# Shift rows in two transfers per head group, and the first key stacks of layer 1 spilled sooner

## What was changed

The shift rows of a head group go out in two transfers of two heads each, where they went in four of one head. Beside layer 1's first two batches, projections, splits and spills move forward in their engines' orders: for the first batch by one block on the engines and by two stores on SyncE; for the second by one step (two for some of the pieces), with SyncE spilling its keys ahead of stacking its queries.

```diff
-    SHIFT_DMAS = 4
+    SHIFT_DMAS = 2
...
-                for n in range(HG):
-                    dst = Qs[q][0][64 * (n % 2) + KROWS:64 * (n % 2) + SROWS] if ph is outer else \
-                        Qs[q][n % 2][SHIFT_ROW:SHIFT_ROW + 2]
-                    sp.dma_start(dst[:, 2 * g + n // 2, :], shift[g % 2][n::HG, :]).then_inc(rows_shifted(ph, g), 16)
+                for n in range(2):
+                    dst = Qs[q][0][64 * n + KROWS:64 * n + SROWS] if ph is outer else Qs[q][n][SHIFT_ROW:SHIFT_ROW + 2]
+                    sp.dma_start(dst[:, 2 * g:2 * g + 2, :], shift[g % 2][n::2, :]).then_inc(rows_shifted(ph, g), 16)
...
-                        next_ready("stack_q", i, q, cur, nxt)
-                        next_ready("spill_k", i, q, cur, nxt)
+                        if ph is layer[1] and i == NB:
+                            next_ready("spill_k", i, q, cur, nxt)
+                            next_ready("stack_q", i, q, cur, nxt)
+                        else:
+                            next_ready("stack_q", i, q, cur, nxt)
+                            next_ready("spill_k", i, q, cur, nxt)
                         if cur and ph is not outer:
                             shift_rows(ph, i, q, 2)
                         next_ready("stack_k", i, q, cur, nxt)
...                                              # SyncE, beside the expert blocks
                 store_block(j)
-                if j == NBLK - 2:
+                if j == NBLK - 4:
                     ready1("spill_q", NB, 0)
-                if j == NBLK - 1:
+                if j == NBLK - 3:
                     ready1("spill_k", NB, 0)
...                                              # GpSimd, layer 1's first batch: splits for the second
-                    for at_, piece in ((9, ("q", 0)), (9, ("q", 1)), (10, ("q", 2)), (11, ("k", 0)), (11, ("k", 1)), (12, ("k", 2))):
+                    for at_, piece in ((8, ("q", 0)), (8, ("q", 1)), (9, ("q", 2)), (9, ("k", 0)), (10, ("k", 1)), (10, ("k", 2))):
...                                              # ScalarE, the same batch
-                                if n == 0 and k == (10 if late else 5):
+                                if n == 0 and k == (9 if late else 5):
                                     next_ready("k_full", i, q, cur, nxt)
-                                if n == 1 and k == (10 if late else 5):
+                                if n == 1 and k == (9 if late else 5):
                                     next_ready("k_high", i, q, cur, nxt)
...                                              # ScalarE, beside the expert blocks
                 if j == NBLK - 3:
                     ready1("q_full", NB, 0)
                     ready1("q_high", NB, 0)
-                if j == NBLK - 2:
                     ready1("k_full", NB, 0)
                     ready1("k_high", NB, 0)
-                if j == NBLK - 1:
+                if j == NBLK - 2:
                     ready1("v", NB, 0)
...                                              # TensorE, layer 1's first batch
-                            if k == (9 if late else 4):
+                            if k == (8 if late else 4):
                                 next_ready("k", i, q, cur, nxt)
...                                              # TensorE, beside the expert blocks
                 if j == NBLK - 3:
-                    ready1("q", NB, 0)
+                    ready1("k", NB, 0)
                 if j == NBLK - 2:
-                    ready1("k", NB, 0)
-                if j == NBLK - 1:
                     ready1("v", NB, 0)
...
                 if j + 1 < NBLK:
                     blk_T(j + 1)
+                if j == NBLK - 3:
+                    ready1("q", NB, 0)
                 if j:
                     blk_down(j - 1)
```

## The program it belongs to

```python
mod = (silu(c) @ wmod).reshape(8, 6, 1, 128);  sa, ca, ga, sb, cb, gb = mod[:, 0], ..., mod[:, 5]
h = layernorm(x) * (1 + ca) + sa
x = x + ga * attn_outer(h)        # 16 heads of 8 channels; t = xh @ (tril @ tril.T); softmax(t . xh / sqrt(8)) @ V; out @ Wo.T
h = layernorm(x) * (1 + cb) + sb
for l in range(2):                # two causal transformer layers
    h = h + attn_l(LN(h))         # 16 heads of 8 channels, q, k, v projections with biases, causal softmax
    g = LN(h)
    # l = 0: every token goes to its 2 best of 8 experts; l = 1: every batch goes to the 2 best of 8
    h = h + sum_of_two_experts(gelu(g @ w1 + b1) @ w2 + b2)
out = x + gb * h
```

## Baseline

| | |
|---|---|
| time, median of 3 runs (lowest, highest) | 1678.66 us (1666.13 to 1680.38) |
| the profiled execution: time, span | 1660.54 us, 1659.0 us |
| busy in the span: PE, DVE, ACT, POOL | 83%, 69%, 57%, 45% |
| mean granted clock of TensorE, as a share of full speed | 0.93 |
| PE busy in 1083 to 1104 us (21 us), and DMA share there | 0.34 us, 0.85 |
| PE busy in 1148 to 1161 us (13 us), and DMA share there | 0.27 us, 0.76 |
| PE and DVE busy in 1161 to 1500 us (339 us) | 296.21 us, 292.52 us |
| PE's waits for stacked keys in 450 to 880 us, layer 0's attention | 8.1 us in 6, longest 2.6 |
| shift-row transfers: number, size | 384 of 2.0 KB |

### Profiler output for the unedited kernel

One profiled execution on the slowest core, in us unless ns is written; L12 is line 12 of the kernel. 1 busy time (PEld: TensorE's weight loads), 2 busy tenths in 40 slices (PEclk: granted clock), 3 DMA queues, 4 the chain that ended last, 5 costly groups with the idle time before them and its releaser, 6 DMA issues. The chain is left out here.

```text
span 1659.0 us, 34784 instructions
## 1 busy us (share of the span) xinstructions
PE 1385.0 (83%) x9761; PEld 711.0 (43%) x9825; DVE 1152.2 (69%) x3991; ACT 938.4 (57%) x2082; POOL 754.3 (45%) x910
## 2 busy tenths in 40 slices
PE   4589988998976898988897799935888888996996
PEld 2123322333322444444444699812344444443675
DVE  4589989999926889899894111136888988881343
ACT  1177777777752666666665455504565666664432
POOL 5222323323324457777756331455576765433122
PEclk8599999999985999999999899957999999997998
DMA  3734333444221323333321344444223443302331
GB/s 80 206 109 128 78 109 90 116 121 116 63 79 25 73 61 86 90 88 73 63 53 37 115 145 140 125 105 93 68 55 71 97 92 84 85 22 72 96 102 37
DMA packets 94273, 147.12 MB, mean 89 GB/s; under 512 B 15559, under 2 KB 79262, under 8 KB 89182
## 3 DMA queue, kind: packets, MB, share of 16 engines
q1 hardware_dynamic: 85774, 105.19, 27.2%
q0 software_dynamic: 8320, 39.86, 7.6%
HBM read 93.45 MB, written 69.86 MB: 98 GB/s over the span
## 5 line engine op out<-in xcount | busy, mean ns | idle before, releaser
L1092 ACT ACTIVATE work<-bank 128x512 f32<-128x512 f32 (+3 forms) x1536 | 676.8, 495 | 402.2 <-PE bank L1954 376.3
L1939 PE MATMUL bank<-stacks 48*128 48x512 bf16 (+4 forms) x1536 | 469.6, 343 | 128.4 <-DMA stacks<-k_parts_dram 64.2
L1540 DVE CUSTOM_DVE_ANT_0 bank<-bank,mask_q 128x512 f32<-128x512 f32 (+3 forms) x1024 | 480.6, 510 | 106.1 <-PE bank L1939 99.8
L1954 PE MATMUL bank<-stacks 50*128 50x512 bf16 (+4 forms) x1472 | 426.2, 332 | 29.0 <-ACT work L1092 20.8
L1543 DVE TENSOR_REDUCE row_max<-bank 128x1 f32<-128x512 f32 x512 | 324.0, 681 | 46.8 <-PE bank L1939 43.8
L1969 PE MATMUL bank<-work,Vt 128*32 128x512 f32 (+3 forms) x3072 | 332.9, 505 | 17.1 <-ACT av_sb L1098 13.1
L848 POOL TENSOR_SCALAR_AFFINE_SELECT work<-work 128x512 f32<-128x512 f32 x256 | 163.1, 637 | 274.9 <-ACT work L1092 274.2
L1954 PEld LDWEIGHTS bank<-stacks 128*128 128x128 bf16 (+1 forms) x1536 | 136.8, 101 | 320.4 <-ACT work L1092 238.6
L1939 PEld LDWEIGHTS bank<-stacks 112*128 112x128 bf16 (+1 forms) x1536 | 135.5, 98 | 240.6 <-DVE row_max L1540 110.7
L1540 DVE DVE_READ_ACCUMULATOR2_ANT row_max<- 128x1 f32 x1024 | 142.6, 139 | 0.1
L1724 DVE TENSOR_TENSOR av_sb<-bank,work 128x256 f32<-128x256 f32 x39 | 16.6, 425 | 143.9 <-PE bank L2133 143.3
(11 more groups left out here) (255 smaller groups left out, 1747.9 us busy)
## 6 DMA issues: line engine op xcount, KB each, us to landing
stacks<-q_parts_dram SPq DMA_DIRECT2D x48, 384.0 KB, 5.3
stacks<-k_parts_dram SPq DMA_DIRECT2D x48, 384.0 KB, 5.6
work<-in_L_ffn_e_w_dram POOLq DMA_DIRECT2D x39, 256.0 KB, 3.0
q_parts_dram<-q_parts SPq DMA_DIRECT2D x48, 192.0 KB, 2.7
w_sb<-in_L_ffn_e_w_dram SPq DMA_DIRECT2D x32, 256.0 KB, 2.9
q_parts_dram<-q_parts SPq DMA_DIRECT2D x48, 128.0 KB, 2.7
stacks<-shift SPq DMA_DIRECT2D x384, 2.0 KB
k_parts_dram<-k_parts SPq DMA_DIRECT2D x32, 192.0 KB
```

The costliest lines, as they stand in the source:

```text
L1092: act.activation(probs(ph, step)[:, second_head(ph, n), :], bank_k(ph, u)[:, 0:w], ACT.Exp, scale=SCALE).then_inc(s["exp_done"], 1)
L1540: dve.tensor_tensor_reduce(bank_q(ph, v)[:, 0:w], bank_q(ph, v)[:, 0:w], mask_q[:, S - w:S], 1.0, NEG, ALU.add, ALU.max, row_max[:, at:at ...
L1939: pe.matmul(bank_q(ph, v)[:, 0:w], queries[rows_, h // 2, c * P:(c + 1) * P], Ks[q][rows_, h // 2, 0:w], start=True, stop=True).then_inc(s ...
L1954: pe.matmul(bank_k(ph, u)[:, 0:S - lo], Ks[q][rows_, h // 2, c * P:(c + 1) * P], queries[rows_, h // 2, lo:S], start=True, stop=True).then ...
```

## On the chip

Change in run time: -1.1%.

| | before | after |
|---|---|---|
| median of four runs each, us | 1673.61 | 1649.88 |
| ratio of the runs, 95% interval | | 0.9887 (0.9841 to 0.9933) |
| the profiled execution: time, span, us | 1660.54, 1659.0 | 1656.12, 1654.6 |
| mean granted clock in it | 0.93 | 0.948 |

The change makes the kernel 1.13% faster, some 19 us by the ratio; the medians of four differ by 23.7 us. Executions of one kernel spread over 20 us (29 of the kernel before: 1656.37 to 1678.01 us), so the two traces, whose spans differ by 4.4 us, are compared stretch by stretch and not by their ends.

The account below looks back on a forecast made before the run. The prediction took SyncE's single order of transfers, with the key stack issued last, to bound the kernel. Gains of 8, 4.5 and 6 us, put together as 18 us, gave 1661 us, 8 times in 10 between 1648 and 1674.

Parts of the forecast that it names:

- the steady batches: Twelve batches of both layers: halved shift-row issue sends key stacks 1.2 us sooner; 12 to 14 us, counted 8 after VectorE.
- the first start: Layer 1's first batch: spills two stores up, GpSimd's splits the limit; spills and stacks about 4 us sooner, 4.5 us gained.
- the three terms: Steady batches of both layers 8 us, layer 1's first batch 4.5 us, its second batch 6 us; together 18 us.
- the way to slower: Layer 1's starts: spills await splits and hold stores, earlier splits delay masks; both about 4 us later, 1686 us.
- The second start: Layer 1's second batch: key spill 4 to 6 us up, halved rows 1.2 us more, stacks overlapping a little: 6 us.

## Afterwards

### Why the prediction was right in direction and close in its sum, and where steps missed

**The main cause.** The kernel became 1.13% faster (ratio 0.9887, 0.9841 to 0.9933) because key stacks reach TensorE sooner at the starts of layer 1's first two batches, and, in what looks the smaller part, ahead of every steady batch. With the earlier spills alone the kernel took 0.9939 of its time (0.9903 to 0.9975), 10.2 us less; with two shift transfers in place of four alone 0.9969 (0.9939 to 0.9998), 5.2 us less; with both, run beside them, 0.9894, 17.7 us less. The parts add within their intervals, which also overlap each other.

**Sum and base.** The prediction took off 18 us (8 for the steady batches, 4.5 for the first start, 6 for the second, 18.5 in fact). The ratio gives 19. Its time of 1661 us lay 11 us above the measured 1649.88, mainly because it was reckoned from a median of three runs, 1678.66 us; 29 later runs of the kernel before gave 1668.11. That the sum came out so near is partly luck: in the traces the three terms measure 5.2, 3.2 to 4.9 and 3.5 to 4.5 us, 12 to 15 together. The interval of the ratio, 11 to 27 us, holds that too; where the other 4 to 7 us lie, if they are there, no trace shows.

**The steady batches, predicted 8 us: the mechanism held, the term was too large.** It was said that the rows' issue halves (2.49 to 1.37 us), so that TensorE's 1.3 us of wait for the key stack fall by most of that, and that VectorE takes a part back. The waits did go, 6.7 us in five batches to none. But TensorE then waits for VectorE's maxima at the same place: 1.10 to 1.55 us at the starts of six batches became 0.82 to 0.83 us, and 0.60 to 0.61 us at eleven of the twelve starts of two other traces with two transfers. Batches became shorter by 0.43 us each in the traces, and with the halved rows alone the time fell by 5.2 us. VectorE took back over half of the 1.1 us of issue saved, where the prediction allowed a third or a little more.

**Place, not number, shown by doubling.** With the transfers of the third head group's rows, right ahead of the key stack, raised from four to eight, the kernel took 1.0402 of its time; with those of the first group raised likewise, 0.9982. In a steady batch of the kernel before SyncE was idle for 3.6 us behind the first group's rows and issued the key stack 0.1 us behind the third's.

**What the prediction left out: a second gate.** It took the third group's rows as the only thing ahead of the key stack. With the stack issued ahead of those rows the kernel was not faster but 0.6% slower (1.0059): the stack then waited for its spill to land and went out 0.85 us sooner on the mean of 13 batches instead of 2.5, and TensorE waited for the rows instead, 31.9 us in 16. The two gates end within about a microsecond of each other, and halving the rows moves both, since the second group's rows are ahead of the key spill. What made that kernel lose 9.8 us isn't settled.

**The first start, predicted 4.5 us.** GpSimd's splits were named as the limit, and they were: the query spill went out at 1079.49 us, 0.1 us behind the last split. Reckoned from TensorE's last matmul of the experts, the key stack is issued 5.3 us sooner (9.6 us behind it before, 4.3 after), but its transfer took longer, 13.4 us from issue to the first score against 11.3. The wait fell from 20.9 to 17.7 us in one trace of the change and to 16.0 and 16.1 in two others with the same spills: 3.2 to 4.9 us. Four other traces with the old spills had waits of 19.8 to 20.8 us, so one trace is good to about a microsecond. A part of what the prediction named as the way to slower did happen: a block's store, ready at 1080.82 us, left only behind the query spill at 1083.53 us, and GpSimd's gathers of the next batch's rows waited 2.48 us for stores behind the last split. Reckoned from TensorE's last matmul, though, they began where they did before, 0.6 us ahead of it; the key stack is what moved, into the midst of them. Ten gathers were issued between the stack's issue and the first score, against five before, and in 1086 to 1104 us the DMA engines' busy share was 0.94 against 0.86. That the gathers slowed the stack is read from the overlap alone; no run removed them. It agrees with the Trainium skill, "DMA: Bandwidth & Descriptors", section "Issuing engines are not separate DMA queues": transfers of all issuing engines run on the same 16 DMA engines and interleave.

**The second start, predicted 6 us.** From the first batch's first score to the second's it is 57.4 us in the kernel before, and 53.5, 53.9 and 52.9 us in the three traces with the earlier spills: 3.5 to 4.5 us. Three other traces with the old spills had 56.5 to 58.8 us. The key stack was issued 7.8 us earlier in the batch (42.2 us behind its start against 50.0), more than the 5.2 to 7.2 forecast, but took 10.83 us to land against 6.94: it now follows the query stack by 2.6 us instead of 10.6 and moves together with it. From its issue to the first score it took 9.4 to 11.3 us in the three traces with the earlier spills and 7.2 to 7.4 in four with the old ones. The prediction allowed for a little overlap; half of what the earlier issue gained was lost again, by the overlap as far as the traces show. The 1.2 us that the halved rows were to add here came to 0.4 to 1.0: 53.9 us is the trace with four transfers.

### What to carry to other kernels

Where one engine issues many small transfers in one order, count the issue time between the event that frees a transfer and the transfer that the bound engine waits for; 1.1 us off there was worth 0.43 us a batch, 2.8 us more there cost 4.8 us a batch, and as many transfers added elsewhere cost nothing. Before moving a transfer ahead in such an order, look for its second gate: what its own semaphore waits for, and who waits for what it overtakes. In this kernel a transfer issued sooner, into a stretch where the DMA engines are busy, gained less than it was moved: 5.3 us of issue became 3.2 to 4.9 us, and 7.8 us became 3.5 to 4.5.

### What the hardware showed that was not expected

With the transfers of the third head group's rows raised from four to eight, 2.8 us more of issue ahead of each key stack cost 4.8 us a batch. TensorE's waits there grew from 1.1 to 1.6 us to 4.1 to 5.1 us, and in the 6 us behind each of six starts in layer 1 the granted clock was 0.50 to 0.72, a mix of the 1.2 and 2.4 GHz levels, where behind the short waits it was 1.00 at all six starts. This agrees with the Trainium skill, "TensorE: Matmul & The Clock Gate", section "Part 1: The HAM clock gate (the "warmup" mystery)": the half clock is the default, and activity releases it. The kernel before had its own slow stretches some 12 us into two batches (0.83 and 0.66), so over whole batches of layer 1 the clock differed by less, 0.94 against 0.98. So a wait at a batch's start has a price that isn't even: in this kernel taking away waits of 1.1 to 1.6 us gained 0.43 us a batch, and letting them grow by 3.1 us cost 4.8.
